# A gap of 352 bytes a partition ahead of the ring of x, in a fused kernel of a state-space mixer and an expert layer

### Which function is being tuned?

```python
def mixer_layer(x):
    xn = layernorm(x) * ln_g + ln_b
    x_proj, z = split(xn @ W_in.T + b_in)                   # 512 -> 2 x 512
    x_mean = causal_conv(x_proj @ W_B.T * dt.mean(), decay) # 16 channels, 2048 steps
    y = (x_mean @ W_C.T + D_skip * x_proj) * silu(z)
    return y @ W_out.T + b_out + residual

def expert_layer(x):
    xn = x / rms(x) * norm_weight
    logits = xn @ router_weight.T + router_bias
    idx = top_k(logits.T, 512)                              # each expert takes its 512 best tokens
    h = gelu(einsum('ecd,efd->ecf', xn[idx], fc1) + fc1_bias)
    y = einsum('ecf,edf->ecd', h, fc2) + fc2_bias
    return scatter_add(y * gates) / gate_sums

x = x + layernorm(mixer_layer(layernorm(x)))
x = x + layernorm(expert_layer(layernorm(x)))
```

### Which lines change?

A buffer of 352 bytes a partition, which nothing reads or writes, is named ahead of `xg`. `xg` and all that is allocated behind it until the mixer ends (buffers of `prepare` and of the mixer) start 352 bytes higher, at 1088 modulo 2048 where they were at 736. The buffers of the experts stay where they were. No instruction is added or removed.

```diff
--- before.py
+++ after.py
@@ -167,6 +167,7 @@
         self.mv = sbm("mv", [P, GROUPS, GT, 2], F32)
         self.scale = sbm("scale", [P, GROUPS, 2, GT], F32)
         self.ptok = sbm("ptok", [P, GROUPS, GT, 2 * S], F32)
+        self.phase = sbm("phase", [P, 88], F32)
         self.xg = sbm("xg", [P, GT, GT, D], F32)
 
 
```

### What does the profiler show before the change?

The page is one execution under the profiler, slowest core; times in us unless marked ns, Lnnn a source line. Parts: engine busy times, 40 slices in busy tenths (PEclk is TensorE's granted clock), DMA queues, the critical chain, the costliest instruction groups (busy, mean ns, idle before and its releaser), DMA issues.

```text
span 2327.9 us, 33290 instructions
## 1 busy us (share of the span) xinstructions
PE 2159.5 (93%) x10719; PEld 1735.9 (75%) x10719; DVE 1640.6 (70%) x3058; ACT 979.6 (42%) x1607; POOL 1096.1 (47%) x1337
## 2 busy tenths in 40 slices
PE   8989999999999116999999999999999999999996
PEld 5667777777777105888888888888888888888885
DVE  6845555555545696878878787878778777878775
ACT  5643333333232103444544545544545545444542
POOL 5635656565656502263463453453453453453523
PEclk9999999999999557999999999999999999999998
DMA  8752525353523208787887877877877877887870
GB/s 294 192 154 98 180 100 178 102 176 104 174 89 114 65 11 168 121 181 156 147 177 158 149 167 165 150 162 164 153 162 159 157 162 157 158 169 143 169 150 36
DMA packets 372457, 341.78 MB, mean 147 GB/s; under 512 B 33824, under 2 KB 298032, under 8 KB 371280
## 3 DMA queue, kind: packets, MB, share of 16 engines
q1 hardware_dynamic: 342352, 254.62, 50.7%
q0 software_dynamic: 27136, 84.41, 12.2%
q10 hardware_dynamic: 2816, 0.80, 0.2%
HBM read 237.92 MB, written 101.83 MB: 146 GB/s over the span
## 4 chain that ended last, share of the span: by engine, by line
PE 61%; DVE 1%; DMA 0%; issue 0%; POOL 0%; ACT 0%; POOLq 0%; DVEq 0%
PE bank L1364 60%; PE bank L1392 1%; DMA e_xe<-xn,e_idx 0%; PE bank L1357 0%; POOL out_dram L1733 0%; DVE e_both L1568 0%; DVE e_six L1594 0%; DVE e_hot_hi L1513 0%; DVE e_done L1603 0%; POOL e_xe L1760 0%; DVE e_done L1600 0%; DVE e_hot_tok L1520 0%; DVE e_fold L1607 0%; DVE e_hot_lo L1516 0%; DVE e_xet L1622 0%
## 5 line engine op out<-in xcount | busy, mean ns | idle before, releaser
L1364 PE MATMUL bank<-e_w,e_hr 128*128 128x512 f32 x3072 | 738.7, 390 | 0.0
L1364 PE MATMUL bank<-e_xet,e_w 128*128 128x512 f32 x3072 | 735.3, 389 | 1.7 <-DVE e_xet L1622 1.7
L1364 PEld LDWEIGHTS bank<-e_xet,e_w 128*128 128x128 f32 x3072 | 576.5, 188 | 121.6 <-issue 1.9
L1364 PEld LDWEIGHTS bank<-e_w,e_hr 128*128 128x128 f32 x3072 | 574.5, 188 | 118.3
L1434 ACT ACTIVATE e_h<-bank,b 128x512 f32<-128x512 f32 x256 | 176.5, 689 | 706.9 <-issue 492.9
L1496 DVE TENSOR_TENSOR e_hr<-e_h,e_hr 128x512 fp32r<-128x512 f32 x256 | 176.5, 690 | 303.0 <-ACT e_hr L1436 302.9
L824 PE MATMUL bank<-m_xt,w_in 128*128 128x512 f32 x1536 | 374.9, 400 | 1.4 <-DVE m_xt L1012 1.4
L1685 POOL DMA_INDIRECT e_xe<-xn,e_idx_part x240 | 276.1, 1151 | 144.9 <-issue 83.5
L824 PEld LDWEIGHTS bank<-m_xt,w_in 128*128 128x128 f32 x1536 | 286.9, 189 | 68.1 <-DVE m_xt L1012 1.8
L1704 POOL DMA_INDIRECT rows<-e_both,e_idx_acc x60 | 61.3, 1021 | 348.1 <-DVE e_both L1568 339.0
L824 PE MATMUL bank<-w_out,m_yr 128*128 128x512 f32 x768 | 191.2, 401 | 0.0
(11 more groups left out here) (278 smaller groups left out, 2310.7 us busy)
## 6 DMA issues: line engine op xcount, KB each, us to landing
e_w1n<-in_L_ffn_fc_weight_dram SPq DMA_DIRECT2D x256, 256.0 KB, 7.1
e_w2n<-in_L_ffn_fc_weight_dram SPq DMA_DIRECT2D x256, 256.0 KB, 7.7
xg<-in_L_attn_x_dram SPq DMA_DIRECT2D x32, 1024.0 KB, 8.7
rows<-m_zero SPq DMA_DIRECT2D x16, 1056.0 KB, 8.5
out_dram<-m_v SPq DMA_DIRECT2D x16, 1024.0 KB, 4.3
rows<-m_v SPq DMA_DIRECT2D x16, 1024.0 KB, 6.5
xn<-m_xn SPq DMA_DIRECT2D x16, 1024.0 KB, 5.3
toep<-decay SPq DMA_DIRECT2D x32, 276.0 KB, 6.9
```

The lines of the kernel that those rows point to most:

```text
L1364: ins = pe.matmul(bank, w, m, start=first_mm and n == 0, stop=last_mm and n == len(ops) - 1)
```

### What were the times without the change?

| | us |
|---|---|
| time, median of 3 (lowest, highest) | 2331.98 (2331.88, 2333.29) |
| time of the profiled execution | 2329.71 |
| its span | 2327.9 |
| PE busy | 2159.5 (93%) |
| DVE busy | 1640.6 (70%) |
| POOL busy | 1096.1 (47%) |
| ACT busy | 979.6 (42%) |

### Faster or slower?

| | before | after |
|---|---|---|
| time, median, us (lowest to highest, 4 runs each) | 2332.09 (2331.88 to 2333.29) | 2317.02 (2316.87 to 2318.66) |
| profiled execution, us | 2329.71 | 2317.03 |
| its span, us | 2327.9 | 2315.2 |
| PE busy, us | 2159.5 | 2145.4 |

The instructions are the same, 33290 of them.

The account below looks back on a forecast made before the run. The prediction took TensorE to bound the first two stages, the mixer having most of the matmuls. From a gain between 0 and 25 us it held about 3 us likeliest: 2332 - 3 = 2329 us, range 2308 to 2336 us.

Parts of the forecast that it names:

- TensorE bounds the mixer, and only its instructions matter: First two stages: TensorE busy 98.94 and 98.41 of 100 us; only a shorter instruction there reaches the end.
- the 13 us from busy time over count: Mixer's matmuls against the experts': 4 ns on 1536 and 9 ns on 768 more busy time, 13 us.
- the gain was put at 3 us: Whole kernel: of a gain between 0 and 25 us, about 3 us held likeliest, 2332 to 2329 us.
- no change beyond 0.2%: Whole kernel: time stays within 0.2%, chance 0.48, against 0.40 for faster and 0.12 for slower.
- both cases: Whole kernel: within 0.2%, chance 0.48, or faster by over 0.2%, chance 0.40.
- the one that discounted those 13 us: Mixer issues one instruction each 218 ns, experts one each 223, so the mixer isn't clearly slower at all.
- the doubt about the banks: Mixer: VectorE and ScalarE read its banks more often, which could make the 11 ns by itself.
- the 11 ns between the durations: Mixer's matmuls average 400 and 401 ns, experts' 389 and 390; as a cost of place on 2304, 25 us.
- 2309 us, the strongest rival: Mixer: place sets the matmul's pace, which falls to the experts', about 2309 us; faster by over 0.2% had 0.40.
- The way to the slower side: Mixer: equal places make operand reads collide, 4 ns on each of 2304 matmuls, 9 us, 2341 us; slower had 0.12.

### Why was the prediction right in its range and wrong in its size?

All kernels that differ in the mixer beside each other. x's buffers were put at other places by another size of the gap: from the top of the table none, then 224, 160, 416, 96, 352 and 352 bytes, the kernel with all at 1120 having 32 bytes more ahead of the weights. Places are modulo 2048. The difference is x's place less the weights', modulo 256. Busy is that of the product with `w_in` and of the one with `w_out`; the distances are from the start of one matmul to the start of the next of the same product, means of those under 260 ns, worked out from the starts in the traces.

| place of x, of the weights | difference mod 256 | time, us | busy, us | distance, ns |
|---|---|---|---|---|
| 736, 1088 (before) | 160 | 2332.09 | 374.9, 191.2 | 233.9, 233.1 |
| 960, 1088 | 128 | 2327.1 | 372.7, 190.6 | 232.2, 232.4 |
| 896, 1088 | 64 | 2323.94 | 369.0, 191.2 | 229.2, 233.5 |
| 1152, 1088 | 64 | 2323.91 | 368.9, 191.2 | 229.9, 233.5 |
| 832, 1088 | 0 | 2318.2 | 365.8, 187.2 | 227.7, 227.6 |
| 1120, 1120 | 0 | 2317.61 | 366.0, 187.6 | 227.9, 228.3 |
| 1088, 1088 (after) | 0 | 2317.02 | 365.4, 187.3 | 227.6, 227.8 |

**The cause.** The time from one float32r matmul of 128 x 128 by 512 columns to the next depends on how far apart, modulo 256 bytes of a partition, its weights and its moving operand (the one of 512 columns) stand. Before, they were 352 bytes apart and a matmul started each 233 to 234 ns; with equal places it is each 228. The 2304 matmuls of the mixer gave back 13.4 us of busy time on the engine that bounds the stage, and the stage from its first to its last such matmul got 13.3 us shorter. Where the experts' operands, at equal places both before and after, were put 32 bytes apart, their 6144 matmuls took 40.0 us more busy time and the kernel 41 us more than the changed one, 2358.13 us. A start at a multiple of 64 bytes isn't what counts: with the weights and the mixer's large buffers all 32 bytes off one, the kernel took 2317.61 us. That it goes by 256 bytes rests on two pairs: places 256 bytes apart gave the time of equal ones (2318.2 us), and differences of +64 and -192 gave the same time (2323.91 and 2323.94 us). Nor is it that x's buffers meet the reads and writes of other engines otherwise: they all moved together, and in this stage TensorE alone reads the weights. The rest of the 15 us between the medians, under 2 us, is within what single executions differ: those of the kernel before, timed again beside the other kernels, ran from 2327.79 to 2333.87 us.

**Right: TensorE bounds the mixer, and only its instructions matter.** The prediction held that nothing but a shorter matmul could reach the end. GpSimd was busy for no less time after the change, 1097.3 us against 1096.1. VectorE's subtraction into `m_yr` did get faster, from a mean of 963 ns to one of 902, but it doesn't set the time: with x at 896 and at 1152 it has means of 1167 and 947 ns, and the kernel takes the same time to 0.1 us.

The group of that subtraction over the whole span, of the kernel before, of the kernel after, of the one with x at 896 and of the one with x at 1152 (busy us, mean ns, idle before):

```profile
L1065 DVE TENSOR_TENSOR m_yr<-m_yz,m_yr 128x512 fp32r<-128x512 f32 x64 | 61.6, 963 | 44.0 <-ACT m_yr L923 44.0
```

```profile
L1066 DVE TENSOR_TENSOR m_yr<-m_yz,m_yr 128x512 fp32r<-128x512 f32 x64 | 57.7, 902 | 44.1 <-ACT m_yr L924 44.1
```

```profile
L1066 DVE TENSOR_TENSOR m_yr<-m_yz,m_yr 128x512 fp32r<-128x512 f32 x64 | 74.7, 1167 | 44.1 <-ACT m_yr L924 44.1
```

```profile
L1066 DVE TENSOR_TENSOR m_yr<-m_yz,m_yr 128x512 fp32r<-128x512 f32 x64 | 60.6, 947 | 44.0 <-ACT m_yr L924 44.0
```

**Right in its sum, and by luck: the 13 us from busy time over count.** The prediction took the mixer's matmuls to cost 4 and 9 ns more than the experts', 13 us in all, from busy time over count (244 and 249 ns against 240). The busy time fell by 13.4 us. But its parts came out as 6 and 5 ns (9.5 us / 1536, 3.9 us / 768), not 4 and 9: one term was 3.4 us too small and the other 3.0 us too large, so that the sum is right because the two errors cancel. The mixer's matmuls differ from the experts' in more than place. After the change those of `w_in` take 238 ns of busy time each, less than the experts' 240, and those of `w_out` still 244.

**Wrong: the gain was put at 3 us, and no change beyond 0.2% held for likeliest; it was 15 us, 0.6%.** The range was wide enough for both cases, and of the two the wrong one was held for the likeliest. The step that failed is the one that discounted those 13 us, because the mixer issues an instruction each 218 ns (100 us / 457 is 219) and the experts one each 223. That average mixes kinds: 148 of the 176 matmul instructions of a mixer's group are long ones, 84%, against 6144 of 6544 of the experts', 94%. The 28 short ones, from whose starts it is about 100 ns to the next start, pull the mixer's mean down by more than place costs. Between the starts of matmuls of one kind it was 233 to 234 ns against 227, 3% slower, in the same trace. That reading would have shown that the mixer is the slower one, though not yet that place is the reason; only moving the buffers shows that.

**Wrong for half: the doubt about the banks.** The prediction held that reads of the banks by VectorE and ScalarE could make the 11 ns between the durations by themselves. These reads are the same after the change, and yet the means fell by 6 and 5 ns and the medians to the experts' 389. The other half, means still at 394 and 396 ns, is there with the two operands at equal places too. The starts in the trace after show where it is: of a run of `w_in` matmuls behind the transposes the first is followed by the next after 296 ns in the mean, the next three distances are 233 to 235, and beyond the first twelve it is 226.7, as in the experts. What makes the first ones slow no run took apart.

**Right in its mechanism, wrong by its size: 2309 us, the strongest rival.** This rival, that place sets the matmul's pace and the mixer falls to the pace of the experts, is what happened: 227.6 and 227.8 ns from start to start, against 226.7 and 226.9. Its time was too low, since it charged each matmul the 11 ns between the mean durations (25 us, which would even be 2307), and of the 11 ns only 5 to 6 were place. The way to the slower side, equal places that make the reads collide, is the reverse of what was measured.

**What isn't settled.** That the weights' read and the moving operand's read get in each other's way is the likely reading, since the difference of the places counts, and since weights are loaded while matmuls run: in 100 us of the mixer the loads were busy for 77.93 us and the matmuls for 98.94. No run took that overlap away, so it is argued and not shown. The Trainium skill, SBUF — State Buffer, section "Who interferes with whom", gives TensorE two read ports, one for the moving operand and one for weight loads, and calls them independent. Here a gap of 32 bytes ahead of the experts' activations, which moved them away from the weights, took the distance between matmuls from 226.7 to 233.2 ns, while moving both operands by 32 bytes in the mixer cost nothing; so for float32r operands the measurement speaks against full independence. The same page, section "Operand start alignment", wants an operand at a multiple of its element's size and says that this is about legality, not speed; all starts here meet that rule, and those 32 bytes off a multiple of 64 cost nothing by themselves (2317.61 us).

### What carries over to other kernels?

Where float32r matmuls of this shape bound a stage, put weights and moving operands at the same place modulo 256 bytes of a partition; here that was worth 5 to 7 ns of about 230 on each, 2 to 3%, for at most 352 bytes of room. Other types and shapes were not measured. Small buffers between large ones shift all that comes behind them, so a buffer added anywhere can bring or take this. And when two stages run the same instruction, compare the distance between starts of that one kind, not instructions per microsecond of all kinds, nor mean durations of overlapping ones.

### What did the runs show of the hardware?

The distances between matmuls form repeating patterns. Within one product, consecutive distances in ns, examples worked out from the starts in the trace:

```
before, w_in product:      234 235 233 232 238 237 231 | 234 235 233 232 ...
x at 896, w_in product:    226 229 232 | 226 229 232 | 226 229 ...
x at 896, w_out product:   231 236 | 230 236 ...
the same, elsewhere:       233 233 234 | 233 233 234 ...
after, w_in product:       226 232 231 227 227 226 227 227 226 227 227
```

At equal places modulo 256 the stream settles, within about ten matmuls behind a transpose, to the experts' 226 to 227 ns. At a difference of 64 the `w_in` product cycles through values of which the best are as good (226) and the others 3 to 6 ns worse, and the `w_out` product has none as good. In the one x's buffers are the moving operand and in the other the weights, and the two differ: 229 to 230 ns in the mean against 233.5, where at every other difference tried they are within 1 ns of each other. So at 64 bytes a difference and its negative seem not to be worth the same; no run turned the sign within one product. At 32 bytes, in the experts, both signs cost nearly alike: 233.2 ns with the activations as the moving operand and 233.6 with them as weights.

Also not expected: VectorE's subtraction `m_yr<-m_yz,m_yr`, the same instruction each time, has means of 902 ns after, 1167 with x at 896 and 947 with x at 1152. Its operands stand at one place in each of these kernels. It is off the path and was not looked into.
